# A transformer kernel of two attention layers and a routed feed-forward on eight cores: fp32 values in layer A, norms scaled on VectorE and on finished products, other products for layer B's bias and masks, later loads in pieces

## The diff under test

- Layer A's values become plain fp32 products (`token_product`), without `v_a_high`, `v_a_low`, `xt_high` and `xt_low` in layer A.
- Norms: the epsilon is added on DVE, POOL keeps one operation (`power`), and a DVE operation (`normal`) applies mean and scale. For `ln2` DVE only subtracts the mean; the scale goes into the exponential of the route and into `ffn_out`, on the finished product. `x2_plus` therefore also stands on the unscaled sum, and `ffn_out` waits for `ln2_power`.
- `lift` moves from DVE to ACT.
- `qk_bias` becomes one bf16 product per unit: 68 rows hold three pieces of the bias (made on POOL in `bias_pieces`), and `pick` places them.
- Layer B's mask: two constant rows (`HIDE`) hide the other half tile within the score product, and the own half is masked by two products of 64 rows each with the same `tile_position` as the scores.
- The route reads the logits from PSUM; `h_out` goes, the renormalisation joins the last product. `ffn` is split into products of the high tokens (`ffn`) and of the low tokens (`ffn_rest`).
- All 8 PSUM banks are handed out, `pv` may hold two, `ot` is double.
- Loads: `FRONT` in a new order (masks and rows ahead of the values' weight), `wk` and `wbase` laid out by pieces in HBM; w_gate, tri, w_base in four pieces, rows, w_low and the bias's tables are issued by SP in the plan's order, most of them behind a wait for an earlier one; layer B's weights are issued by SP after layer A's last peak rows have landed.
- `WARM_TAIL` is 1.8 instead of 3.2 (8 idle products instead of 15). `work()` has new lengths and `SHIFT` new values, so every engine's order is planned anew.

The diff, cut to its core:

```diff
-WARM_START, WARM_LAST, WARM_TAIL = 3.0, 0.44, 3.2
+WARM_START, WARM_LAST, WARM_TAIL = 3.0, 0.44, 1.8
...
-    for n in range(LATER):
-        add("load", (n,), "ACT", 0.1, [("exp", *exps[n]), ("vv", A, LATE, KC - 1)], landing=2.1)
+    for n, (_, _, size) in enumerate(LATER_PARTS):
+        if n < METERED:
+            ready = [("in", *FRONT[-1][:2])] if n == 0 else [("load", n - 2)] if n > 1 else []
+        else:
+            ready = [("peak_rows", A, LATE, GROUPS - 1)]
...
+FRONT = [("x", 0, 3.8), ("wk", 0, 2.2), ("wk", 1, 1.1), ("wk", 2, 1.1), ("wk", 3, 1.1), ("x", 1, 0.9), ("wq", 0, 3.2), ("masks", 0, 0.7), ("rows", 0, 1.9),
+         ("wv", 0, 3.2), ("wo", A, 3.3)]
+DMA_SPEED = 0.3
+METERED_PARTS = [("wg", 0, 0.28), ("tri", 0, 0.03), ("wb", 0, 0.26), ("wb", 1, 0.26), ("wb", 2, 0.26), ("wb", 3, 0.26), ("row_a", 0, 0.26), ("wl", 0, 0.26),
+                 ("bias", 0, 0.07), ("pick", 0, 0.07)]
+METERED = len(METERED_PARTS)
+LATER_PARTS = METERED_PARTS + [(K, 0, 1.05), ("row_b", 0, 0.52), (2, 0, 1.05), (Q, 0, 1.05), ("rows", 0, 0.1), ("wo", 0, 1.05)]
...
-POOL_BANKS = 7
-MOST = {"s": 2, "st": 2, "products": 2, "turns": 2}
+POOL_BANKS = 8
+MOST = {"s": 2, "st": 2, "products": 2, "turns": 2, "pv": 2}
...
+            def load(n):
+
+                name, c, _ = LATER_PARTS[n]
+                if n == METERED:
+                    for g in range(GROUPS):
+                        sp.wait_ge(peak_in[g], 16 * 2)
+                if name == "wg":
+                    sp.dma_start(w_gate[:, :, :], wgate).then_inc(F["wg_in"], 16)
+                elif name == "tri":
+                    sp.dma_start(tri[:, :, :], c_tri).then_inc(F["tri_in"], 16)
+                elif name == "wb":
+                    if c == 0:
+                        sp.wait_ge(F["wg_in"], 16)
+                    else:
+                        sp.wait_ge(wb_in[c - 2] if c > 1 else F["tri_in"], 16)
+                    sp.dma_start(w_base[:, c], wbase[c]).then_inc(wb_in[c], 16)
+                elif name == "row_a":
+                    sp.wait_ge(wb_in[KC - 2], 16)
+                    sp.dma_start(row[:, 2, :], rows[2:3, :].partition_broadcast(P)).then_inc(F["row_in"], 16)
+                elif name == "wl":
+                    sp.wait_ge(wb_in[KC - 1], 16)
+                    sp.dma_start(w_low[:, :], wlow).then_inc(F["wl_in"], 16)
+                elif name == "bias":
+                    sp.wait_ge(F["row_in"], 16)
+                    sp.dma_start(bias_row[:, :, :], c_bias_row).then_inc(F["bias_row_in"], 16)
+                elif name == "pick":
+                    sp.wait_ge(F["wl_in"], 16)
+                    sp.dma_start(pick[:, :].bitcast(U16), c_pick).then_inc(F["pick_in"], 16)
+                elif name == "row_b":
+                    for i in range(2):
+                        sp.dma_start(row[:, i, :], rows[i:i + 1, :].partition_broadcast(P)).then_inc(F["row_in_b"], 16)
+                elif name == "rows":
+                    sp.dma_start(kt[B][CONSTANT[B]].bitcast(U16), c_rows_kb).then_inc(F["rows_in_b"], 16)
+                    sp.dma_start(qt[B][HIDE].bitcast(U16), c_rows_qb).then_inc(F["rows_in_b"], 16)
+                elif name == "wo":
+                    sp.dma_start(w_out[:, B], wout[B]).then_inc(wo_in[B], 16)
+                else:
+                    sp.dma_start(w_qkv[:, B, name], wqkv[B, name]).then_inc(w_in[(B, name)], 16)
+
...
-                pe.wait_ge(F["bias_row_in"], 16)
-                pe.wait_ge(F["one_ready"], 1)
-                for c in range(KC):
-                    pe.matmul(bank("qk", l, t, u)[:, c * P:(c + 1) * P], bias_row[:, u, c * P:(c + 1) * P], one[:, :], start=c == 0, stop=False,
-                              skip_group_check=True)
+                pe.wait_ge(*done("bias_pieces"))
+                pe.wait_ge(F["pick_in"], 16)
+                pe.matmul(bank("qk", l, t, u), bias_p[:, u, :], pick[:, :], start=True, stop=False, skip_group_check=True)
...
+                if l == A:
+                    token_product(("vv", l, t), xt[:, t], w_qkv[:, A, 2], c)
+                    return
+                pe.wait_ge(*done("w_low", "v_b", c))
+                split_product(("vv", l, t), xt_h[:, t], xt_l[:, t], "v_b", c)
 
...
-                pe.matmul(dst[:, :, keys - P:], eye, mask_s[l][t].rearrange("p (j k) -> p j k", j=1).broadcast_to([P, columns, P]),
-                          start=False, stop=True, skip_group_check=True).then_inc(S["s"], 1)
+                if l == A:
+                    ins = pe.matmul(dst[:, :, keys - P:], eye, mask_s[t].rearrange("p (j k) -> p j k", j=1).broadcast_to([P, columns, P]),
+                                    start=False, stop=True, skip_group_check=True)
+                else:
+                    mask = mask_s[t][:, own(t)].rearrange("p (j k) -> p j k", j=1).broadcast_to([P, columns, OWN])
+                    at_ = keys - P + own(t).start
+                    for side in range(0, P, OWN):
+                        ins = pe.matmul(dst[side:side + OWN, :, at_:at_ + OWN], eye[:, own(t)], mask,
+                                        start=False, stop=True, skip_group_check=True, tile_position=(0, side))
+                ins.then_inc(S["s"], 1)
...
-                split_product(("ffn", l, t), x2t_h[:, t], x2t_l[:, t], "base", c, more=True)
+                for i, w in enumerate(parts["base"]):
+                    ins = pe.matmul(bank("ffn", l, t), x2t_h[:, t, c, :], w[:, c, :], start=c == i == 0, stop=False)
+                if c == KC - 1:
+                    ins.then_inc(S["ffn"], 1)
+
+            def ffn_rest(l, t):
+                pe.wait_ge(*done("x2t_low", l, t))
+                for c in range(KC):
+                    pe.matmul(bank("ffn", l, t), x2t_l[:, t, c, :], parts["base"][0][:, c, :], start=False, stop=False)
 
...
+            def lift(l, t, u):
+
+                act.wait_ge(*done("turn", l, t, u))
+                act.wait_ge(F["bias_in"], 16)
+                for c in range(KC):
+                    part = slice(c * P, (c + 1) * P)
+                    ins = nc.scalar.activation(rest[:, u, t, part], bank("turn", l, t, u)[:, part], ACT.Identity,
+                                               bias=bias_t[:, 2 * u + 1, c:c + 1], scale=bias_t[:, 2 * u, c:c + 1])
+                ins.then_inc(S["lift"], 1)
...
+            def power(name, u, t, kind):
+
+                nc.gpsimd.tensor_tensor(rstd[name][:, u, t, :], spread_of[name][:, u, t, :], neg_half[:, :], ALU.pow).then_inc(S[kind], 1)
...
-            def norm_stats(name, src, u, t, kind, n):
-                nc.vector.bn_stats(stats[name][:, u, t, :], src).then_inc(F[f"{name}_mean"], 1)
+            def norm_stats(name, src, u, t, n):
+                nc.vector.bn_stats(stats[name][:, u, t, :], src).then_inc(F[f"{name}_seen"], 1)
+                dve.wait_ge(F[f"{name}_seen"], n)
+                nc.vector.bn_aggr(means[name][:, u, t, :], stats[name][:, u, t, :]).then_inc(F[f"{name}_mean"], 1)
                 dve.wait_ge(F[f"{name}_mean"], n)
-                nc.vector.bn_aggr(means[name][:, u, t, :], stats[name][:, u, t, :]).then_inc(S[kind], 1)
+                return nc.vector.tensor_scalar(spread_of[name][:, u, t, :], means[name][:, u, t, 1:2], LN_EPS, None, ALU.add)
+
+            def normal(name, dst, src, u, t):
+                return nc.vector.tensor_scalar(dst, src, means[name][:, u, t, 0:1], rstd[name][:, u, t, :], ALU.subtract, ALU.mult)
 
             def ln1_stats(l, t):
                 if l == A:
                     dve.wait_ge(x_in_sem[t], 16)
                 else:
                     dve.wait_ge(*done("ffn_out", A, t))
-                norm_stats("ln1", x[:, t, :], 0, t, "ln1_stats", number[("ln1_stats", l, t)])
+                norm_stats("ln1", x[:, t, :], 0, t, number[("ln1_stats", l, t)]).then_inc(S["ln1_stats"], 1)
+
+            def ln1_norm(l, t):
+                dve.wait_ge(*done("ln1_power", l, t))
+                normal("ln1", xn[:, t, :], x[:, t, :], 0, t).then_inc(S["ln1_norm"], 1)
...
+                nc.vector.tensor_scalar(xn[:, t, :], residual(l, t), means["ln2"][:, 0, t, 0:1], None, ALU.subtract).then_inc(S["ln2_stats"], 1)
...
+            def qk_norm(l, t, u):
+                dve.wait_ge(*done("qk_power", l, t, u))
+                normal("qk", qf[:, u, t, :], qf[:, u, t, :], u, t).then_inc(S["qk_norm"], 1)
...
+                nc.vector.scalar_tensor_tensor(dst, o, erec[:, t:t + 1], w, ALU.mult, ALU.mult).then_inc(S["route_weight"], 1)
...
-                nc.vector.tensor_tensor(residual(l, t), bank("ffn", l, t), residual(l, t), ALU.add).then_inc(S["ffn_out"], 1)
...
+                nc.vector.scalar_tensor_tensor(residual(l, t), bank("ffn", l, t), rstd["ln2"][:, 0, t, :], residual(l, t), ALU.mult, ALU.add)\
+                    .then_inc(S["ffn_out"], 1)
...
-            nc.vector.memset(ps_pv[:, :], 0.0).then_inc(F["pv_zeroed"], 1)
+            nc.vector.memset(ps_pool[:, 0:POOL_BANKS - 1, 0:PACK * P], 0.0).then_inc(F["pool_zeroed"], 1)
...
```

(3 more changed lines are left out.)

493 lines of the change are left out of this document (225 added, 268 removed), and 20 rows, old and new, of the table SHIFT.

## The computation

```python
# layer A's attention, 32 heads of 16
qkv = clip(einsum('bsd,ed->bse', h, Wqkv), -8, 8)
q, k, v = split(qkv);  q = layer_norm(q) * q_ln_w + q_ln_b;  k = layer_norm(k) * k_ln_w + k_ln_b
scores = q @ k^T / 4 + slopes[head] * (key_pos - query_pos), causal
out = softmax(scores) @ v @ Wout^T
# feed-forward, used after each attention
result = x @ W_base^T + b_base
probs = softmax(x @ W_gate^T)            # 8 experts, the best two kept and renormalised
delta = sum over experts of (x @ A_e^T) * route_w_e @ B_e^T
# layer B's attention, over the same sequences, with biases bq, bk, bv, bo
q = x @ Wq^T + bq;  k = x @ Wk^T + bk;  v = x @ Wv^T + bv
out = softmax(q @ k^T / 4, causal) @ v @ Wo^T + bo
```

## The kernel as it stood

| what | value |
|---|---|
| time, median of 3 runs | 172.12 us |
| time of the profiled execution | 172.28 us |
| its span (core 2, the slowest; the others from 167.1) | 170.4 us |
| PE busy | 154.0 us, 90% |
| DVE, ACT, POOL busy | 81.1, 64.3, 57.7 us |
| share of PE in the chain that ended last | 81% |
| layer A's first scores | 40.62 us |
| early x2t | 86.69 us |
| layer B's first scores | 125.08 us |
| last transposes (x2t of B) | 159.07 us |
| last product ends | 167.1 us |

### Its profile

The page is one execution under the profiler, slowest core; times in us unless marked ns, Lnnn a source line. Parts: engine busy times, 40 slices in busy tenths (PEclk is TensorE's granted clock), DMA queues, the critical chain, the costliest instruction groups (busy, mean ns, idle before and its releaser), DMA issues.

```text
span 170.4 us, 3225 instructions; the slowest of 8 cores (167.1 to 170.4 us)
## 1 busy us (share of the span) xinstructions
PE 154.0 (90%) x1210; PEld 102.2 (60%) x1210; DVE 81.1 (48%) x182; ACT 64.3 (38%) x134; POOL 57.7 (34%) x127
## 2 busy tenths in 40 slices
PE   6784999994999999799779998999999999999892
PEld 2233444763566687577468767999965456753470
DVE  2123067888977895131557682033256640133151
ACT  3314428442134466466142324222201437630410
POOL 2207587880522398900254036120024330001300
PEclk9997688886788888888866887688888888888887
DMA  4999994567409888500000000037450000000001
GB/s 116 142 341 303 295 372 146 146 167 208 133 18 327 200 257 273 188 4 0 0 4 0 0 0 0 0 87 197 117 157 5 3 1 7 4 0 4 0 0 62
DMA packets 10743, 18.25 MB, mean 107 GB/s; under 512 B 1860, under 2 KB 7492, under 8 KB 10309
## 3 DMA queue, kind: packets, MB, share of 16 engines
q1 hardware_dynamic: 8850, 12.68, 25.9%
q10 hardware_dynamic: 1878, 5.37, 10.5%
HBM read 12.20 MB, written 0.26 MB: 73 GB/s over the span
## 4 chain that ended last, share of the span: by engine, by line
PE 81%; DMA 9%; issue 3%; ACT 2%; SPq 1%; DVE 1%; POOL 1%
PE ps_pool L674 16%; PE ps_pool L665 11%; PE ps_pool L711 9%; PE ps_pool L742 7%; PE ps_pool L656 7%; PE ps_pv L795 6%; PE ps_pool L769 6%; DMA x<-tokens 5%; PE ps_pool L746 5%; DMA qt_a<-nmt 4%; PE ps_pool L861 4%; PE ps_pool L772 3%; PE ps_pool L838 3%; PE ps_pool L685 2%; PE ps_pool L856 2%
## 5 line engine op out<-in xcount | busy, mean ns | idle before, releaser
L1126 DVE TENSOR_REDUCE pm<-ps_pool 128x2 f32<-128x512 f32 (+1 forms) x36 | 24.2, 689 | 9.1 <-PE ps_pool L746 8.4
L975 ACT ACTIVATE pt<-ps_pool 128x512 f32<-128x512 f32 x36 | 20.6, 597 | 12.1 <-PE ps_pool L772 11.7
L1004 POOL TENSOR_SCALAR ln_rstd<-ln_means 128x1 f32<-128x1 f32 x7 | 2.4, 344 | 48.4 <-DVE ln_means L1072 48.4
L665 PE MATMUL ps_pool<-w_qkv,xt 128*128 128x512 f32 x32 | 18.1, 721 | 0.7 <-ACT xt L879 0.7
L711 PE MATMUL ps_pool<-xt,w_qkv 128*128 128x128 f32 x96 | 14.8, 328 | 0.8 <-ACT xt L879 0.8
L711 PEld LDWEIGHTS ps_pool<-xt,w_qkv 128*128 128x128 f32 x96 | 14.2, 239 | 1.2 <-issue 1.0
L1035 POOL CAST nms<-pm 128x8 bf16<-128x8 f32 (+1 forms) x16 | 3.1, 196 | 33.8 <-DVE pm L1126 31.8
L742 PE MATMUL ps_pool<-kt_a,qt_a 112*128 112x128 bf16 (+1 forms) x64 | 11.1, 288 | 3.1 <-issue 2.6
L861 PE MATMUL ps_pool<-idle 128*128 128x512 bf16 x37 | 12.4, 488 | 1.3 <-POOL idle L1058 1.3
L795 PE MATMUL ps_pv<-pt,v 128*17 128x128 f32 (+1 forms) x384 | 13.4, 272 | 0.0
L746 PE MATMUL ps_pool<-masks 128*128 128x256 bf16 (+1 forms) x36 | 13.2, 365 | 0.0
(11 more groups left out here) (125 smaller groups left out, 306.5 us busy)
## 6 DMA issues: line engine op xcount, KB each, us to landing
w_qkv<-wqkv ACTq DMA_DIRECT2D x6, 512.0 KB, 6.3
...
kt_a<-pieces_t SPq DMA_DIRECT2D x12, 128.0 KB, 2.3
qt_a<-pieces_t SPq DMA_DIRECT2D x12, 128.0 KB, 2.4
kt_b<-pieces_t SPq DMA_DIRECT2D x12, 128.0 KB, 2.4
...
```

Source lines behind the costliest of these rows:

```text
L665: ins = pe.matmul(bank(*unit), a[:, c, :], w[:, c, :], start=c == 0, stop=c == KC - 1)
L975: nc.scalar.activation(pt[:, k % PT_RING, :], bank("st", l, t, n), ACT.Exp, scale=HD ** -0.5).then_inc(S["exp"], 1)
L1126: nc.vector.tensor_reduce(pm[:, unit_no[(l, t)], columns * n:columns * (n + 1)], bank("s", l, t, n).rearrange("p (j k) -> p j k", j=column ...
```

## On the chip

Change in run time: -4.8%.

The changed kernel takes 163.63 us (median of 6 runs), the kernel before 172.5 on the same chip: a ratio of 0.9516, 95% interval 0.9449 to 0.9583. A second comparison on another chip gave 163.64 against 172.66, ratio 0.9496 (0.9346 to 0.9645). An interval and the ratio before it rest on the fast executions alone, in which no die ran behind the other and no time lay over 1.5% above the kernel's fastest, and a median on all of them, so that the quotient of two medians differs a little from the ratio. I had forecast 162.8, in 157.5 to 168.5. The number held; several of its terms did not.

A forecast was written before the change was run, and what follows sets the result against it. PE was taken to bound the kernel, through its work, holes and clock. Terms of -0.5 - 0.5 - 1.25 - 0.8 - 1.2 - 2.7 - 1.0 - 1.3 = -9.25 us gave 162.8 against the median of 172.12; range 157.5 to 168.5.

The forecast's parts named there:

- Start, -0.5: At the kernel's start: second transposes come 0.6 us earlier through a shorter norm; load order and wider memset 0; sum -0.5 us.
- Layer A's values, -0.5: Before layer A's first scores: fp32 products add 2.1 us on PE, pieces come sooner, the 2.62 us hole closes (-2.6).
- -1.25 for the clock: From 41 us: without the hole before layer A's scores, the stretch at clock 0.50 goes, saving 1.25 us.
- Layer A's attention, -0.8: Layer A's attention: layer B's weight loads no longer compete with peak rows; of a 1.07 us PE wait, 0.8 goes.
- My bound of +0.5: Worst case for layer A's attention: metered 256 KB loads lengthen a peak transfer, costing 0.5 us.
- Layer A's tails, -1.2: End of layer A: early tile's transposes fit beside a hole, w_gate's products follow late wo at once; 1.2 us saved.
- Norms, 0.6 each: Each norm's chain after its statistics, moved mostly to DVE, gets 0.4 to 0.7 us shorter; 0.6 taken.
- The second rival: Norms on DVE wait behind POOL operations at shared ports, some 4 us in all; 170 us, chance 0.10.
- Into layer B, -2.7: Between layers: one bias product per unit and a shorter norm chain save 1.8 us, the third unit's bias 0.9.
- The slow stretches: Four stretches at clock 0.50, from 17, 41, 88 and 105 us, each after a hole, each costing 1.25 us.
- Masks, -1.0: Layer B's scores: mask halves side by side save 0.13 us on 4 early banks, 0.07 on 8 late; 1.0 us.
- Last tail, -1.3: Kernel's end: with 8 idle products for 15 and a shorter norm, the last transposes start sooner; 1.3 us saved.

The follow-up runs named there:

- the idle products: The kernel before with 11 idle products on PE ahead of the wait for layer A's first scores: 171.82 us against 172.66.

## Looking back

### Why the prediction was right, and where it was not

The time was right within 1 us, by terms that missed in both directions.

- **Start, -0.5: more.** The second transposes moved from their hole behind early Q's products. PE waits 2.67 for that weight, and still the products start 1.2 sooner (at 14.47, where they stood behind the transposes at 14.92 + 0.75).
- **Layer A's values, -0.5 with the hole gone, and -1.25 for the clock.** The hole went and the clock with it (the idle products show that the stretch at 41 us follows from that hole). The step that failed is "early K's pieces come about 4 us sooner" because ScalarE's detour goes: that detour delayed nothing on the core that I compared. Nor is lifting on ScalarE shorter. Its four operations take 1.50 us (25.46 on core 4) where VectorE's took 1.37, and I had them at 4 x 0.28. By the traces it was the order on PE and SP, untested by itself, and the scores start earlier (34.8) than my 37 to 39.
- **Layer A's attention, -0.8: about +0.4.** The hole near 70 us that the late peak transfers ended, 0.35 to 1.5 us on 7 of 8 cores before, is gone. At 43 to 52 us six cores have holes of 0.3 to 1.3 beside the metered loads, where three had them before; the sum on a core falls from 1.1 to 0.65 in the median. My bound of +0.5 was the fair price for these loads. But the shorter groups of `pv` cost 0.9 more, a term that I didn't have: I had put the second bank for `pv` at 0.
- **Layer A's tails, -1.2: right in place and in size.** Early transposes and router now lie ahead of late wo's last step. The two holes of 0.62 and 0.69 ahead of that step, on all 8 cores before, are on none after.
- **Norms, 0.6 each: 0 in all.** At the start other pieces are awaited, and into layer B VectorE's queue is the longer one. The second rival had this mechanism: the Trainium skill, SBUF — State Buffer, "Who interferes with whom", has one of a two-port VectorE op and a GpSimd op stand still for the other's whole length. The trace of the late norm agrees (1.48 for 0.54), but as a shift of a microsecond at single operations and not as the rival's 170 us in all.
- **Into layer B, -2.7: mis-sized.** The bias alone brings 2.4 to 2.8 on the cores compared, so that part was right. What I costed at nothing, "The casts of v_b, 4 x 0.42 to 0.69, and w_low behind them move to about 80 us, where both engines have holes", stood for 0.9 to 3.2 us on a transfer and made holes of 1.9 us on core 4 and of 5.5 on core 0. I had worked out that the loads land by 93 and asked only whether the products need them; VectorE's in-order queue needed them at 83 to 90.
- **The slow stretches.** I took one per core out, the one at 41 us, and left those at 88 and 105 in. Of the 27 counted before, 15 are gone: 8 around layer A's first scores, all 4 at 85 to 88, where the holes of layer A's tails went too, 2 at the start, and only 1 of the 9 into layer B. That is 1.9 per core, 2.35 us at my price and not 1.25. This hid the miss above.
- **Masks, -1.0: 1.0**, with the two errors told there. **Last tail, -1.3: -1.8**, 1.6 of it ahead of the transposes.

The table puts it together. Up to layer B's first scores I had 6.95 us less (-0.5 - 0.5 - 1.25 - 0.8 - 1.2 - 2.7); its medians give 5.4 - 3.6 + 4.9 = 6.7. Without the clock that is 5.7 forecast and 4.35 measured. The 1.35 between them is less than the 1.9 of the holes that the casts brought and the 0.9 of `pv`, since the scores start earlier than forecast. Behind it, 2.3 forecast and 2.8 measured. So the forecast was right about where PE's time goes in the tails, the bias and the last part. That the sum came within 1 us is luck: the earlier scores and the slow stretches gave most of what the casts and `pv` took, and the last tail 0.5 more than forecast.
